# u rolled by its row tiles, weight loads from SP, one move of the heads' outputs for both graphs

### What does this kernel compute?

```python
# attention stage, H = 12, HD = 32
scores = q @ k.T / sqrt(HD) + beta * adj
scores = where(adj > 0, scores, -9e15)
x = layernorm(x + softmax(scores) @ v)

# graph stage, l = 0, 1, h = x at first
u_left  = h @ (h @ W_left[l].T).T  / sqrt(384)
u_right = h @ (h @ W_right[l].T).T / sqrt(384)
u = u_left * triu(adj, 1) + u_left * diag(adj) + u_right * triu(adj, 1).T
e = exp(u) * adj
ctx = (e / (e.sum(-1) + 1e-10)) @ (h @ W_lin[l].T + b_lin[l])
h = relu((ctx - mean) / (std + 1e-3) * ln_a[l] + ln_b[l])

out = layernorm(x + h)
```

### What was edited?

It does the following.

- The products for `u` keep their shapes, but all four row tiles write to the same 160 columns of PSUM, so that row tile `a` holds the columns from `32a` on, wrapped around (rolled). One DVE product over 128 partitions gates both graphs; one sum of the first and the last 32 columns follows; ACT takes the exponential in seven pieces that roll the columns back, with the division by sqrt(384) as its scale.
- The gate is loaded from DRAM already rolled, a new input `adj_rolled` prepared with the other inputs, and POOL masks only the diagonal squares.
- The heads' outputs of both graphs go through DRAM together: four writes and one fetch for a pair, where there were eight and two.
- ACT issues only the odd ones of the first six weight loads; SP issues all others and the constants of the graph layers.
- The order of every engine's work in a step and the order of tiles in the banks are redone. Of these, TensorE's order is shown.

```diff
@@ gates (POOL)
-                for side in range(2):
-                    last = nc.gpsimd.tensor_tensor(
-                        gate[l][:, :, 1 - side], adj1[l][:, side],
-                        tri[:, side:side + 1, :].broadcast_to([P, G, N]), ALU.mult)
-                last.then_inc(gate_ready[l].sem, 1)
+                own = gate[l][:].rearrange("p b (a q) -> p b a q", q=SQ)[:, :, 0::NQ]
+                nc.gpsimd.tensor_tensor(own, own, tri[:, None].broadcast_to([P, G, 2, SQ]), ALU.mult) \
+                    .then_inc(gate_ready[l].sem, 1)
@@ load_adj1 (SP)
-                sp.dma_start(adj1[l][:, 0], adjT[g.index()]).then_inc(adj1_loaded[l].sem, 16)
-                sp.dma_start(adj1[l][:, 1], adj[g.index()]).then_inc(adj1_loaded[l].sem, 16)
+                sp.dma_start(adj1[l][:], adjT[g.index()]).then_inc(adj1_loaded[l].sem, 16)
+                sp.dma_start(gate[l][:], adj_rolled[g.index()]).then_inc(adj1_loaded[l].sem, 16)
@@ make_u (PE)
-                            last = nc.tensor.matmul(tile[a * SQ:(a + 1) * SQ, b * GN + cols.start:b * GN + cols.stop],
+                            last = nc.tensor.matmul(tile[a * SQ:(a + 1) * SQ, b * U_COLS:(b + 1) * U_COLS],
@@ gate_u, add_u (DVE)
-                for a in range(NQ):
-                    rows = slice(a * SQ, (a + 1) * SQ)
-                    cols = slice(a * SQ, a * SQ + U_COLS)
-                    last = nc.vector.tensor_tensor(gated[rows].rearrange("p b s n -> p b (s n)")[:, :, cols],
-                                                   u_ps[rows, :, cols],
-                                                   gate[l][rows].rearrange("p b s n -> p b (s n)")[:, :, cols], ALU.mult)
+                wait_layer_before(dve, g, l, exp_ready, 1)
+                nc.vector.tensor_tensor(rolled[:].rearrange("p b n -> p (b n)"), ps[tile][:, 0:G * U_COLS],
+                                        gate[l][:].rearrange("p b n -> p (b n)"), ALU.mult) \
+                    .then_inc(u_gated[l].sem, 1)
...
-                nc.vector.tensor_tensor(u[:], gated[:, :, 0], gated[:, :, 1], ALU.add).then_inc(u_ready[l].sem, 1)
+                nc.vector.tensor_tensor(rolled[:, :, 0:SQ], rolled[:, :, 0:SQ], rolled[:, :, N:U_COLS], ALU.add) \
+                    .then_inc(u_ready[l].sem, 1)
@@ exp_gates (ACT)
-                nc.scalar.activation(u[:], u[:], ACT.Exp).then_inc(exp_ready[l].sem, 1)
+                wait_layer_before(act, g, l, att_ready, 1)
+                for a in range(NQ):
+                    rows = slice(a * SQ, (a + 1) * SQ)
+                    if a:
+                        nc.scalar.activation(u[rows, :, 0:a * SQ], rolled[rows, :, N - a * SQ:N], ACT.Exp, scale=TEMPER)
+                    last = nc.scalar.activation(u[rows, :, a * SQ:N], rolled[rows, :, 0:N - a * SQ], ACT.Exp, scale=TEMPER)
+                last.then_inc(exp_ready[l].sem, 1)
@@ park_o, fetch_o (SP)
-            def park_o(g, b):
+            def park_o(g):
...
-                park(o_area[b], o_turned[:, b].rearrange("p i f q -> p i (f q)"), o_parked[b])
+                park(o_area, o_turned.rearrange("p i b f q -> p i (b f q)"), o_parked)
...
-                fetch(o[:, b].rearrange("p i f q -> p (i f q)"), o_area[b], o_moved[b])
+                fetch(o[:].rearrange("p i b f q -> p (i b f q)"), o_area, o_moved)
@@ loads of weights (SP, ACT)
-                    load_weights(sp, 0, CHUNKS)
+                    load_weights(sp, range(0, CHUNKS_QK, 2))
+                    load_weights(sp, range(CHUNKS_QK, CHUNKS))
+                    sp.dma_start(blin[:], blin_rows).then_inc(consts_loaded, 16)
+                    sp.dma_start(ln0[:], ln0_cols).then_inc(consts_loaded, 16)
+                    sp.dma_start(ln1[:], ln1_rows).then_inc(consts_loaded, 16)
...
-            load_weights(act, 1, CHUNKS_QK)
+            load_weights(act, range(1, CHUNKS_QK, 2))
...
-            load_weights(act, CHUNKS_QK + 1, CHUNKS)
-            act.dma_start(blin[:], blin_rows).then_inc(consts_loaded, 16)
-            act.dma_start(ln0[:], ln0_cols).then_inc(consts_loaded, 16)
-            act.dma_start(ln1[:], ln1_rows).then_inc(consts_loaded, 16)
@@ the order in a step (PE)
                 if now: make_v(now, 0)
+                if past: make_hlin(past, 1, 0)
+                if past: make_u(past, 1)
+                if past: make_hlin(past, 1, 1)
                 if now: make_v(now, 1)
-                if past: make_hlin(past, 1, 0)
                 if leaving: make_n(leaving, 0, 0)
                 if leaving: make_n(leaving, 0, 1)
                 if leaving: make_n(leaving, 0, 2)
                 if ahead: make_qk(ahead, 0)
-                if past: make_hlin(past, 1, 1)
-                if leaving: make_hlin(leaving, 0, 0)
                 if ahead: make_qk(ahead, 1)
                 if past: context(past, 1, 0)
                 if past: context(past, 1, 1)
                 if ahead: make_qk(ahead, 2)
                 if leaving: make_u(leaving, 0)
-                if now: attend(now, 0)
                 if ahead: scores(ahead, 0)
+                if leaving: make_hlin(leaving, 0, 0)
                 if leaving: make_hlin(leaving, 0, 1)
                 if last: make_n(last, 1, 0)
-                if last: make_n(last, 1, 1)
+                if ahead: scores(ahead, 1)
+                if now: attend(now, 0)
+                if now: attend(now, 1)
                 if leaving: context(leaving, 0, 0)
                 if leaving: context(leaving, 0, 1)
+                if last: make_n(last, 1, 1)
                 if last: make_n(last, 1, 2)
-                if ahead: scores(ahead, 1)
-                if now: attend(now, 1)
-                if last: make_u(last, 1)
```

More of the change, by code:

```diff
@@ L44 @@
 BANK_TILES = [
[L45 to L53, removed]
+    [Tile("n", (0, 0), 3), Tile("qk", (2,), 0), Tile("hlin", (0, 1), 3), Tile("ctx", (0, 1), 3), Tile("n", (1,
+     2), 4)],
+    [Tile("v", (1,), 1), Tile("u", (0,), 3), Tile("ctx", (0, 0), 3)],
+    [Tile("v", (0,), 1), Tile("qk", (0,), 0), Tile("ctx", (1, 1), 5), Tile("n", (1, 0), 4), Tile("oT", (1,),
+     1)],
+    [Tile("n", (0, 1), 3), Tile("hlin", (0, 0), 3), Tile("oT", (0,), 1), Tile("n", (1, 1), 4)],
+    [Tile("hlin", (1, 0), 5), Tile("n", (0, 2), 3), Tile("scores", (0,), 0), Tile("scores", (1,), 0)],
+    [Tile("u", (1,), 5), Tile("qk", (1,), 0), Tile("scores", (0,), 0), Tile("scores", (1,), 0)],
+    [Tile("hlin", (1, 1), 5), Tile("scores", (0,), 0), Tile("scores", (1,), 0)],
+    [Tile("ctx", (1, 0), 5), Tile("scores", (0,), 0), Tile("scores", (1,), 0)],
 ]
@@ L95, in residual_graph_blocks @@
         w_lo = sb("w_lo", [P, NW, FB, D], F32R)
-        tri = sb("tri", [P, 2, N])
+        tri = sb("tri", [P, 2, SQ])
         bqk = sb("bqk", [P, 2, FB])
@@ L121, in residual_graph_blocks @@
         turned = sb("turned", [P, G * NQ * FB * SQ])
-        o_turned = turned[:].rearrange("p (b a f q) -> p b a f q", b=G, a=NQ, f=FB)
-        o = sb("o", [P, G, NQ, FB, SQ])
+        o_turned = turned[:].rearrange("p (a b f q) -> p a b f q", b=G, a=NQ, f=FB)
+        o = sb("o", [P, NQ, G, FB, SQ])
         res0 = sb("res0", [P, G, D])
@@ L131, in residual_graph_blocks @@
         x1T = sb("x1T", [P, NQ, G, FB, SQ])
-        adj1 = [sb(f"adj1_{l}", [P, 2, G, N]) for l in range(L)]
-        gate = [sb(f"gate{l}", [P, G, 2, N]) for l in range(L)]
+        adj1 = [sb(f"adj1_{l}", [P, G, N]) for l in range(L)]
+        gate = [sb(f"gate{l}", [P, G, U_COLS]) for l in range(L)]
         x1_kept = sb("x1_kept", [P, G, D])
@@ L140, in residual_graph_blocks @@
         nT = sb("nT", [P, FB, G, 2, N])
-        gated = sb("gated", [P, G, 2, N])
+        rolled = sb("rolled", [P, G, U_COLS])
         u = sb("u", [P, G, N])
@@ L167, in residual_graph_blocks @@
         probs_area = [area(f"probs_area{b}", H * SQ) for b in range(G)]
-        o_area = [area(f"o_area{b}", FB * SQ) for b in range(G)]
+        o_area = area("o_area", G * FB * SQ)
         x1T_area = area("x1T_area", G * FB * SQ)
@@ L183, in residual_graph_blocks @@
         probs_parked = [events(f"probs_parked{b}", 16 * NQ) for b in range(G)]
-        o_parked = [events(f"o_parked{b}", 16 * NQ) for b in range(G)]
+        o_parked = events("o_parked", 16 * NQ)
         x1_parked = events("x1_parked", 16 * NQ)
@@ L187, in residual_graph_blocks @@
         pT_moved = [events(f"pT_moved{b}", 16) for b in range(G)]
-        o_moved = [events(f"o_moved{b}", 16) for b in range(G)]
+        o_moved = events("o_moved", 16)
         x1T_moved = events("x1T_moved", 16)
@@ L261, in residual_graph_blocks @@
         Q_SCALE = float(HD) ** -0.5
+        TEMPER = float(D) ** -0.5
         def apart(engine, value):
@@ L316, in tile_before, with load_weights @@
             return None, 0
-        def load_weights(engine, c0, c1):
-            for c in range(c0, c1, 2):
+        def load_weights(engine, chunks):
+            for c in chunks:
```

(124 more changed lines are left out.)

25 lines of the change are left out of this document (10 added, 15 removed).

### Where does the old version spend its time?

One profiled execution on the slowest core, in us unless ns is written; L12 is line 12 of the kernel. 1 busy time (PEld: TensorE's weight loads), 2 busy tenths in 40 slices (PEclk: granted clock), 3 DMA queues, 4 the chain that ended last, 5 costly groups with the idle time before them and its releaser, 6 DMA issues.

```text
span 2572.5 us, 84893 instructions
## 1 busy us (share of the span) xinstructions
PE 2469.6 (96%) x26624; PEld 2315.1 (90%) x26624; DVE 2284.9 (89%) x7900; ACT 1404.6 (55%) x4764; POOL 1019.0 (40%) x1163
## 2 busy tenths in 40 slices
PE   3799999999999999999999999999999999999996
PEld 3799999999999999999999999999999999999985
DVE  4689999999999999999999999999999999999986
ACT  4455555555555555555555555555555555565542
POOL 0133343443443444434443443444433434434443
PEclk8899999999999999999999999999999999999998
DMA  5676676676676676676676676676676676676662
GB/s 163 205 222 207 207 220 203 201 227 200 205 227 197 204 231 197 201 230 198 204 233 195 204 234 194 204 233 196 203 232 195 203 230 199 202 226 201 201 197 67
DMA packets 373446, 527.25 MB, mean 205 GB/s; under 512 B 107408, under 2 KB 299408, under 8 KB 373392
## 3 DMA queue, kind: packets, MB, share of 16 engines
q1 hardware_dynamic: 370656, 523.01, 66.6%
q10 hardware_dynamic: 2736, 3.55, 0.4%
HBM read 299.90 MB, written 226.49 MB: 205 GB/s over the span
## 4 chain that ended last, share of the span: by engine, by line
PE 91%; DVE 3%; DMA 2%; issue 1%; ACT 1%; POOL 1%; SPq 0%; ACTq 0%; POOLq 0%; DVEq 0%
PE ps L964 24%; PE ps L965 23%; PE ps L966 23%; PE ps L1053 8%; PE ps L1072 7%; PE ps L1014 4%; PE ps L1027 4%; ACT scored L601 1%; DMA probsT<-probs_area 0%; DVE scored L744 0%; DMA ln<-in_ln 0%; SPq L378 0%; DVE scored L755 0%; DVE gated L822 0%; DMA h1T<-y_area 0%
## 5 line engine op out<-in xcount | busy, mean ns | idle before, releaser
L601 ACT ACTIVATE scored<-scored,neg_max 128x128 f32<-128x128 f32 x1536 | 594.9, 390 | 281.5 <-DVE inv_sum L768 279.9
L964 PE MATMUL ps<-hT_hi,w_lo 128*128 128x256 f32 x2304 | 662.6, 288 | 5.4 <-POOL hT_lo L530 5.4
L965 PE MATMUL ps<-hT_lo,w_hi 128*128 128x256 f32 x2304 | 644.5, 280 | 0.0
L966 PE MATMUL ps<-hT_hi,w_hi 128*128 128x256 f32 x2304 | 643.9, 279 | 0.0
L744 DVE CUSTOM_DVE_ANT_0 scored<-ps,bias 128x128 f32<-128x128 f32 x1536 | 351.9, 285 | 110.7 <-PE ps L1014 85.6
L964 PEld LDWEIGHTS ps<-hT_hi,w_lo 128*128 128x128 f32 x2304 | 433.1, 188 | 15.4 <-issue 6.8
L965 PEld LDWEIGHTS ps<-hT_lo,w_hi 128*128 128x128 f32 x2304 | 433.4, 188 | 8.5
L966 PEld LDWEIGHTS ps<-hT_hi,w_hi 128*128 128x128 f32 x2304 | 432.6, 188 | 0.0
L499 POOL TENSOR_TENSOR rstd<-var,half 128x2 f32<-128x2 f32 x128 | 88.4, 690 | 844.0 <-DVE var L900 498.1
L621 ACT ACTIVATE nT<-ps 128x512 f32<-128x512 f32 x384 | 227.3, 593 | 302.1 <-PE ps L966 301.8
L964 PE MATMUL ps<-xT_hi,w_lo 128*128 128x256 f32 x1152 | 342.9, 298 | 31.2 <-POOL xT_lo L494 30.5
(11 more groups left out here) (96 smaller groups left out, 5695.0 us busy)
## 6 DMA issues: line engine op xcount, KB each, us to landing
probs_area<-scored SPq DMA_DIRECT2D x512, 192.0 KB, 3.4
probsT<-probs_area SPq DMA_DIRECT2D x128, 768.0 KB, 4.4
xT_raw<-in_xT SPq DMA_DIRECT2D x64, 384.0 KB, 3.3
adj<-in_adj SPq DMA_DIRECT2D x192, 128.0 KB, 2.2
o_area<-turned SPq DMA_DIRECT2D x512, 48.0 KB, 1.7
o<-o_area SPq DMA_DIRECT2D x128, 192.0 KB, 3.0
x_nat<-in_x SPq DMA_DIRECT2D x64, 384.0 KB, 3.2
x1T_area<-turned SPq DMA_DIRECT2D x256, 96.0 KB, 2.3
```

Of the source, the lines that this page charges most:

```text
L601: last = nc.scalar.activation(scored[:, b, :, n], scored[:, b, :, n], ACT.Exp, bias=neg_max[:, b, n:n + 1], scale=-1.0, accum_out=row_sum[ ...
L964: nc.tensor.matmul(out_, a_lo, b_hi, start=start, stop=False)
L965: nc.tensor.matmul(out_, a_hi, b_lo, start=False, stop=False)
L966: return nc.tensor.matmul(out_, a_hi, b_hi, start=False, stop=stop)
```

### How long did it take before?

| | before |
|---|---|
| time, median of 3 | 2582.53 us |
| profiled execution: time / span | 2574.24 us / 2572.5 us |
| mean granted TensorE clock | 0.991 |
| PE busy | 2469.6 us (96%) |
| DVE busy | 2284.9 us (89%) |
| ACT busy | 1404.6 us (55%) |
| POOL busy | 1019.0 us (40%) |
| DMA | 527.25 MB, mean 205 GB/s |
| chain that ended last, by engine | PE 91%, DVE 3%, DMA 2%, issue 1%, ACT 1%, POOL 1% |

### What was expected?

The prediction took TensorE to bound the kernel where the change acts. From 2582.5 us it took 10 us of idle time and 4 us at the ends, giving 2568.5, stated as 2568 us, between 2542 and 2594.

### Faster or slower?

Change in run time: -0.72%.

The kernel after takes 2562.76 us (median of 4 runs, 2560.12 to 2567.39), the kernel before beside it 2582.02 us. The ratio is 0.9928, with a 95% interval of [0.9913, 0.9943]: 0.7% faster, 19 us.

A forecast was written before the change was run, and what follows sets the result against it.

The forecast's parts named there:

- idle time of TensorE: Steady stretch: 18 to 24 us could return; half, 10 us, counted, as DVE with slack frees PSUM banks earlier.
- the ends: Start and end, PE busy 18.39 of 30 us and 12.15 of 27 us: the order saves 4 us.
- DVE loses 1.9 us for each gating: DVE's gating products and sum shrink by 1.9 us per pair and layer, about 240 us, off the end-setting path.
- The exponential takes seven small instructions: On ACT, one instruction of 419 ns becomes seven, 1.7 us; 165 us more work, for which ACT has room.
- The chain through the gating: At the start and end of the kernel, this chain becomes about 0.6 us shorter.
- Loads from one queue: Weights issued from one queue cost nothing, since the first 30 us move 245 GB/s in any case.
- the joined transfers: Joining the heads' outputs spares transfers, which do not hold PE up; no time counted.
- The strongest way to the other side: New order leaves PE waiting 0.5 us in each of 64 steps, 32 us, about 2600 us; chance of slower 0.22.

### Why was the prediction right, and where its reasons were not?

The forecast was 2568 us: 10 us less from idle time of TensorE and 4 us less at the ends. Measured were 2562.8 us, inside the range, but the number owes much to luck: it is what is left of a gain of some 42 us and a loss of some 23 us, and the forecast had neither.

The main cause of the 19 us is a wait of TensorE that went away. In the kernel before, the DVE instruction that sums the two halves of `u` was held up by POOL's affine product (the scaling of the normalised `y`), 1.24 us instead of 0.42, because it stood right behind the normalisation that releases POOL. The attention tile then came late to TensorE, and a step, one pass of the pipeline, took 38.9 us instead of 38.15. Exchanging these two lines of DVE's order alone, with no roll, took the old kernel from 2584.9 to 2543.2 us. The change contains the same exchange in its new order, and in the kernel after each sum takes 0.22 us and each step 38.50 us. With these two lines put back alone, the kernel after took 2578.9 us, 0.9979 of before, so most of the gain was gone; there TensorE waited ahead of the scores, whose PSUM banks DVE emptied late, and not for the attention tile.

Why that is 19 us and not 42: with no such wait in either, the new order has steps of 38.50 us and the old one, with the exchange alone, of 38.17. The difference of 0.33 us in some 57 steps, 19 us, is given back; some 4 us more are not accounted for. In the trace the difference lies at the borders of TensorE's blocks: the `u` products of layer 0 take 1.77 us to the next block instead of 1.65, and the four `hlin` blocks (the products with `W_lin`) 6.58 us instead of 6.40. The products use tiles of three shapes in the rows, 128*128, 128*32 and 32*128, and in one step the shape changes eight times in the new order and six times in the old one. Whether the two additional changes cause the difference was not tested. The Trainium skill, TensorEngine Tiling (Array Packing), section "Key Properties", says that changing the tiling mode drains TensorE. The trace agrees as far as this: in the old order with the exchange, a block of 18 matmuls takes 2.52 us ahead of the `u` products and 2.13 us ahead of another block of full tiles.

- *TensorE bounds the kernel, and the steady stretch can return its idle time, 18 to 24 us; half of it, 10 us, as DVE with slack frees PSUM banks earlier.* This is the step that failed. That TensorE bounds the kernel was right. But all of the idle time came back, some 21 us at 0.39 us a step; the wait was for the attention tile and not for banks; and it came from one instruction in a bad place and not from the amount of work. The idle time, 3.06 and 4.08 us in 400, was also read from an execution in which 16 of 54 steps happened to be undisturbed; in a second trace of the same kernel, of a more typical execution, it is 5.64 and 5.13 us. And it was no ceiling: the exchange alone returned 42 us.
- *DVE loses 1.9 us for each gating, about 240 us in all, off the path.* The traces have 2.60 less 0.71 us, 1.9. DVE's busy time fell by only 137 us against the first trace of before and 147 us against the second, as other instructions grew: the normalisation of `y` from 477 to 671 ns on average. In the kernel after, its halves that ran beside POOL's subtraction for `hT_lo` took 865 ns on average and all others at most 483 ns, which looks like a hold-up of the same kind at another place. What the roll is worth depends on the rest: alone in the old order it took 2584.8 to 2566.4 us, with the sum already in its good place only 2543.2 to 2541.3, and without it the new order takes 2655.1 us, with steps of 39.89 us, though no sum is held up there. The old order did not need the roll, the new one does.
- *The exponential takes seven small instructions, 1.7 us, and ACT has room.* They take 1.98 us, and ACT's busy time rose by 195 us where 165 were counted. ACT has room, but with the roll in the old order DVE waited for them by up to 0.7 us at a time. The chain through the gating was to become 0.6 us shorter; with 0.71 and 1.98 us in place of 2.60 and 0.42 it became 0.33 us shorter.
- *The ends give 4 us.* Between the second trace of before and that of after the last three steps gave 4.5 us and the start 0.8 us. For the start that says little: up to the first product for `u` it took 113.3 us in the trace of after and 120.4 us in that of a kernel with the same loads.
- *Loads from one queue and the joined transfers cost and give nothing.* With either put back alone the kernel took 2567.7 and 2565.4 us, 0.9923 of before each, where the whole change has 0.9928.
- *The strongest way to the other side, 0.5 us of waits in each step of the new order.* Not as a wait, but the new order does lose 0.33 us a step at the borders of blocks. The price of this way was also added up wrongly: 2582.5 + 32 - 4 is about 2610 us and not 2600, and both lie above the stated range.

### What carries over to other kernels?

Where an engine that seems to have no slack delivers late, look first for one of its instructions whose duration has two values (median against longest, or a mean between them), and at what another engine does in the same moment; to move it may give more than to make all the others cheaper. Read a steady stretch by the length of single steps and in more than one execution: a mean over 400 us hid two kinds of steps. And a new order that leaves no waits can still be the slower one, so compare it with the old order without its wait.

### What was not expected of the hardware?

DVE and POOL hold each other up for the better part of an instruction: DVE's sum and POOL's product took 1.24 and 1.10 us in one step of the kernel before, 0.42 and 1.44 us in another. The sum of 64 columns in the rolled kernel was held up by as much as the one of 256 columns, 0.82 us (0.22 to 1.04, 0.42 to 1.24). The recorded starts do not tell which of the two pays: in both steps the sum starts 0.14 us behind the product. One execution of the kernel before had 16 short sums in 54 steps, another none. The Trainium skill, SBUF — State Buffer, section "Who interferes with whom", has it that a DVE instruction with two SBUF inputs and a GpSimd instruction that reads SBUF contend for a shared pair of ports, and that issue order decides who blocks. The traces agree with the first: the sums, with both inputs in SBUF, doubled on average (421 to 839 ns), while the gating products, with one input in PSUM, took at most 0.50 us beside POOL's products for the gate. The second they do not show, since POOL's product starts first in both steps and only in one of them holds up the sum.

TensorE's busy time said nothing of the 0.33 us a step between the orders: 400.00 of 400 us in both. The weight loads did: PEld, their busy time, has 372.83 us in the kernel after and 376.89 in the old order without the wait, 1.1% more work in the same time. The Trainium skill, Perfetto Trace Analysis, section "Identifying the Most-Contended Engine", calls matmul busy time a bad measure and the weight loads' busy share a good one; these two rows agree.
